# Who adds the causal mask in layer 0: TensorE for the row units, VectorE for the column units

### What does this kernel compute?

```python
dt = softplus(dt + dt_bias); A = -exp(A_logs); da = exp(dt * A); dtx = dt[..., None] * xh
def step(h, inp):                        # over L = 4096 positions
    da_t, dtx_t, B_t, C_t = inp
    h = da_t[..., None, None] * h + dtx_t[..., None] * B_t[:, :, None, :]
    y_t = einsum('bhpn,bhn->bhp', h, C_t)
    return h, y_t
y = ys + Ds[None, None, :, None] * xh
```

### What does the change do?

For the row units TensorE writes the mask as before. For the column units its two mask matmuls (512 and 256 columns) are gone, the first head product of each region starts the accumulation, and VectorE adds the mask in place in PSUM, one instruction of 128x768. It does so after the state updates and before the multiplication of C in its own order, raises a new semaphore, and ScalarE's exponential of a column unit waits for that semaphore.

```diff
@@ TensorE, b_prepare
             at0, at1 = bank(("b.prepare", u, 1)), X.bank(("b.prepare", u, 0))
-            mm(at0[:, :], K.ONEB, K.NEGB[:, :].unsqueeze(1).to_broadcast([128, 4, 128]), True, False)
-            mm(at1[:, 0:256], K.ONEB, K.NEGB[:, :].unsqueeze(1).to_broadcast([128, 2, 128]), True, False)
+            if k == 0:
+                mm(at0[:, :], K.ONEB, K.NEGB[:, :].unsqueeze(1).to_broadcast([128, 4, 128]), True, False)
+                mm(at1[:, 0:256], K.ONEB, K.NEGB[:, :].unsqueeze(1).to_broadcast([128, 2, 128]), True, False)
...
-                t = mm(out, rl[:, 1, q:q + 128], rl[:, 0, q:q + 128], False, True)
+                t = mm(out, rl[:, 1, q:q + 128], rl[:, 0, q:q + 128], k == 1, True)
@@ ScalarE, b_prepare
-        ac.wait_ge(*X.at("b_decay", u + 1))
+        if u % 2:
+            ac.wait_ge(*X.at("b_causal", u // 2 + 1))
+        else:
+            ac.wait_ge(*X.at("b_decay", u + 1))
@@ VectorE, new
+    def b_prepare(u, p):
+
+        if p == 1 and u % 2:
+            d = K.PU[:, 1, 0:768].rearrange("p (h t) -> p h t", h=6)
+            v.wait_ge(*X.at("b_decay", u + 1))
+            tt(d, d, K.NEGB[:, :].unsqueeze(1).to_broadcast([128, 6, 128]), ADD).then_inc(S["b_causal"], 1)
```

More of the change, by code:

```diff
@@ L333 @@
 COMPUTE = ("a_turn a_xT a_proj a_rows a_tproj a_tk a_img a_bc a_skip a_pair "
-           "b_dve b_fill b_act b_soft b_pe b_dx b_decay b_exp pe_bank act_copy b_mix b_ce b_st b_zero b_state b_y b_ysum "
+           "b_dve b_fill b_act b_soft b_pe b_dx b_decay b_causal b_exp pe_bank act_copy b_mix b_ce b_st b_zero b_state b_y b_ysum "
            "c_z c_silu c_yr c_out c_xo c_h c_hact c_hs c_mlp c_x1 "
@@ L1792, in h_gates @@
             tt(o, o, K.GATE[i % 2][:, strip(j)], MUL).then_inc(S["h_g"], 1)
-    do = {"a.begin": a_begin, "a.conv": a_conv, "b.setup": b_setup, "b.mix": b_mix,
+    do = {"a.begin": a_begin, "a.conv": a_conv, "b.setup": b_setup, "b.prepare": b_prepare, "b.mix": b_mix,
           "b.out": b_out, "b.add": b_add, "c.begin": c_begin, "c.gate": c_gate, "c.outp": c_outp, "c.mlp2": c_mlp2,
```

### What does the profiler show before the change?

How to read it: one execution, slowest core, us unless ns; L and a number is a source line. 1 busy time by engine, 2 the same in 40 slices (tenths; PEclk the granted TensorE clock), 3 DMA queues, 4 the chain that set the end, 5 groups by cost and what they waited for, 6 DMA issues and landing times. The chain is left out here.

```text
span 2334.4 us, 29878 instructions; the slowest of 8 cores (2291.5 to 2334.4 us)
## 1 busy us (share of the span) xinstructions
PE 1804.6 (77%) x10022; PEld 777.6 (33%) x10116; DVE 1691.3 (72%) x1339; ACT 1211.0 (52%) x1987; POOL 1477.6 (63%) x754
## 2 busy tenths in 40 slices
PE   6996999999998846777656766646787787776778
PEld 3553677744433312222212111111222222222425
DVE  3775566611134435879879999899999998988993
ACT  3663333323455646857747656545545544544542
POOL 2564677600000215978868888788888888887982
PEclk9997899999998978879878877777988998878877
DMA  3212222200101155666665665766665477578562
GB/s 102 77 52 78 78 69 78 62 18 27 41 21 41 45 114 146 165 165 165 170 159 149 179 160 139 185 152 138 155 153 147 124 173 180 138 175 186 133 148 82
DMA packets 149630, 278.16 MB, mean 119 GB/s; under 512 B 32124, under 2 KB 81384, under 8 KB 149480
## 3 DMA queue, kind: packets, MB, share of 16 engines
q1 hardware_dynamic: 149480, 276.25, 46.6%
HBM read 204.61 MB, written 70.98 MB: 118 GB/s over the span
## 5 line engine op out<-in xcount | busy, mean ns | idle before, releaser
L1914 POOL TENSOR_TENSOR SC<-SC,BRS 128x1024 f32<-128x1024 f32 x384 | 900.8, 2358 | 230.9 <-PE PY L712 113.7
L1763 DVE TENSOR_TENSOR_SCAN SC<-SC,CR,PU 128x1024 f32<-128x1024 f32 x245 | 574.9, 2347 | 75.4 <-ACT SC L1124 45.2
L712 PE MATMUL PU<-PTS,SELB 128*128 128x512 bf16 x594 | 219.3, 447 | 356.2 <-DVE SC L1763 318.1
L1124 ACT ACTIVATE SC<-SC,A 128x1024 f32<-128x1024 f32 x329 | 375.2, 1142 | 145.6 <-DMA SC<-dld 145.6
L1538 DVE TENSOR_TENSOR PU<-PU,BRS 128x1024 f32<-128x1024 f32 x329 | 397.8, 1209 | 41.8 <-PE PU L712 41.5
L712 PE MATMUL PY<-SC,CB 128*32 128x256 f32 x3072 | 282.1, 449 | 0.9 <-ACT YS L1124 0.4
L712 PEld LDWEIGHTS PU<-PTS,SELB 128*128 128x128 bf16 x658 | 52.6, 103 | 540.0 <-issue 532.9
L1763 DVE TENSOR_TENSOR_SCAN SC<-SC,PU 128x1024 f32<-128x1024 f32 x84 | 192.1, 2287 | 37.1 <-ACT SC L1124 27.5
L1883 POOL TENSOR_TENSOR RB<-RB,BRS 96x504 f32<-96x504 f32 x8 | 10.0, 1251 | 297.0 <-ACT BRS L1124 297.0
L712 PE MATMUL PB<-RA,PX 96*128 96x512 f32 x288 | 170.1, 681 | 2.5 <-issue 1.9
L1860 POOL TENSOR_TENSOR RB<-RB 128x768 f32<-128x768 f32 x64 | 116.1, 1851 | 68.9 <-ACT RB L1124 68.9
(11 more groups left out here) (297 smaller groups left out, 3195.6 us busy)
## 6 DMA issues: line engine op xcount, KB each, us to landing
SC<-dld SPq DMA_DIRECT2D x192, 512.0 KB, 5.7
BRS<-bcd SPq DMA_DIRECT2D x64, 512.0 KB, 9.7
PTS<-ptd SPq DMA_DIRECT2D x288, 64.0 KB, 4.3
ptd<-RA SPq DMA_DIRECT2D x22, 576.0 KB, 4.1
yd<-YS SPq DMA_DIRECT2D x96, 128.0 KB, 3.8
tkd<-RB SPq DMA_DIRECT2D x32, 230.0 KB, 2.7
RA<-tkd SPq DMA_DIRECT2D x32, 230.0 KB, 2.8
RA<-tkd SPq DMA_DIRECT2D x64, 115.0 KB, 2.8
```

The lines of the kernel that those rows point to most:

```text
L712: return nc.tensor.matmul(out, w, x, start=start, stop=stop, skip_group_check=True)
L1124: return ac.activation(out, in_, f, **kw)
L1763: v.tensor_tensor_scan(h, a, x, 0.0 if first else K.CR[:, gi:gi + 1], MUL, ADD).then_inc(S["s_scan"], 1)
L1914: po.tensor_tensor(K.HC[:, w % NHC, :], K.H[:, w % NH, :], K.BR[:, (w // 24) % NBR, 1, w % 2, :], MUL).then_inc(S["s_mulC"], 1)
```

### How long did it take before?

| what | before |
|---|---|
| median of 3 runs | 2325.0 us |
| the profiled execution's own time | 2336.22 us |
| its span (slowest of 8 cores) | 2334.4 us |
| granted TensorE clock, mean of that core | 0.858 |
| layer 0's scan in that trace | 237 to about 460 us |

### What happened to the run time?

Slower: a run takes 1.0% more time than it did.

The change made the kernel slower: 2346.47 us median of 4 runs (2337.34 to 2359.89) against 2323.69 us (also 4 runs), a ratio of 1.0103 with a 95% interval of 1.0072 to 1.0135. Measured once more beside the experiments, the same kernel took 2341.75 us against 2325.99 us, ratio 1.0039 (1.0011 to 1.0067). The forecast was 2324 us, within 2315 to 2330.

A forecast was written before the change was run, and what follows sets the result against it. A loop through VectorE's state updates, TensorE's B-C product and output, and VectorE's taking of that output was held to bound the round; 0 in steady rounds and about -1 us at the start gave 2324 us, range 2315 to 2330.

The forecast's parts named there:

- TensorE's stream: Scan of layer 0: if it were the true bound, 32 x 0.33 us give -10.6 us, 2314 us; faster by over 0.2%: 0.27.
- the two matmuls save nothing at the full clock: Column unit's mask matmuls, 0.33 us a round, end ahead of TensorE's product waiting for VectorE; counted as nothing at full clock.
- Nothing of this is on the loop: VectorE's addition, the column exponential from 351.01 to about 351.9 and GpSimd's later product: 0 in the steady rounds.
- GpSimd's product moves by 0.4 us into its idle time: Behind the column unit's later exponential, GpSimd's product was to start 0.4 us later at no cost to the round.
- The addition at 0.95 us: VectorE's new mask addition behind the state updates: 768 columns estimated at 0.95 us, from 1.21 us for 1024.
- about 0.4: VectorE's C product was to use about 0.4 us of its gap, so 0.9 us stay free beside the addition.
- the gap of 2.23 us: VectorE's idle time between the state updates' end at 350.91 and the row unit's output at 353.47; room for the addition.
- The clock: Only the first two rounds ran at the lower clock, where TensorE bounds; removed matmuls save about 1 us there in all.
- The strongest way to slower: Late exponential holds GpSimd's product, or longer addition pushes the output sum: 0.3 us in 32 rounds, +10 us, 2335 us; 0.13.

### Why was the prediction wrong?

The main cause of the measured outcome: the scan of layer 0 became 12 us longer (228.9 to 241.0 us, median of 8 cores; 212.9 to 225.9 us behind its first two rounds), in two parts. About 6 us come from the addition: it makes ScalarE's exponential of the column unit late, GpSimd's product on it starts 0.2 us later, and VectorE's product with C, which is held until GpSimd ends, makes every round 0.2 us longer. About 7 us are a lower granted clock of TensorE that came with the removed matmuls: behind the first two rounds it dropped to its lower level again and again ("drops" below), or stayed at 0.81. With the mask kept on TensorE and the addition made as well, the scan behind the first two rounds took 218.7 us and no core had a drop; with the matmuls removed and no addition it took 212.5 us on the core that kept the full clock, and 216.7 us as the median, six cores being at a clock of 0.81; with both, 225.9.

Point by point:

- That TensorE's stream does not bound the round, and that the two matmuls save nothing at the full clock: right. With the two matmuls removed and no addition made, a round took 6.76 us against 6.74.
- "Nothing of this is on the loop", said of the addition and of the later exponential and GpSimd product behind it: wrong, and this step failed first. The prediction drew the loop as VectorE's state updates, TensorE's product and output, VectorE's output sum, with GpSimd beside it and free time to spare. It did not read the row behind the output sum. VectorE's product with C for the column unit takes 0.6 us when it starts ahead of GpSimd, but took 1.50 us in the kernel before and ended 0.49 us after GpSimd's product. GpSimd's two products (3.61 us) were therefore on the loop. With half of GpSimd's column product left out, that C product took 1.03 us and about half of the rounds fell from 6.74 to between 6.3 and 6.5 us; the others waited for a DMA, so that the average round stayed the same.
- "GpSimd's product moves by 0.4 us into its idle time": the shift was right in kind, though about 0.2 us: the second product, which had followed the first without a pause, now started 0.16 us behind its end. But it was not idle time. A full-clock round went from 6.74 to 6.95 us. ScalarE made late by a filler copy, with nothing new on VectorE, gave the same 6.94 us.
- The addition at 0.95 us, estimated from the 1024-column product: it took 1.17 us as the median of 32, 0.95 us at least. (Moved behind the row unit's C product it took 0.95 us in every round.) The C product behind it, "about 0.4": it took 1.79 us where GpSimd's product had started 0.37 us before it. So the gap of 2.23 us filled up. This by itself cost nothing: the round was the same without the gap (6.96 us with the addition and all matmuls) and with it (6.94 us with ScalarE made late).
- The clock: the prediction counted it only for the first two rounds. It took the freed TensorE time as neutral, and so put the larger part of the loss at nothing. With the change the granted clock dropped to 0.50 (1.2 GHz) for some microseconds in 7 of the 29 rounds behind the first two on core 0, and a round with a drop took 8.57 to 8.95 us; on two other cores a steady 0.81 took the place of most drops and cost as much. With the two matmuls back and the addition kept, the round at the full clock was as long (6.96 us) and core 0 had no drop in any of the 29: the two kernels differ in those matmuls alone. The other traces bear it out: the two traces of the change have drops there on all 16 cores and the two other kernels without the column units' mask matmuls on seven of 16 cores; the four kernels with these matmuls have none on 32. The Trainium skill says in "TensorE: Matmul & The Clock Gate" (Part 1, What's actually happening) that the clock depends on how busy the engine has been of late; the pair of traces agrees.
- The strongest way to slower was named, the late exponential that holds GpSimd's product, at 0.3 us a round. The mechanism is the one found, measured at 0.2 us a round, but slower by over 0.2% had a chance of only 0.13, and the clock was not among its terms. That its +10 us lies close to the 10 us by which the median core became slower is luck, as more than half of the scan's loss is the clock's.

The mutual hold of VectorE and GpSimd is told by the Trainium skill, "GPSIMD Engine Reference" (8. Key points): they share SBUF interfaces, with contention when VectorE's instruction has two SBUF inputs. The traces agree as far as they go: the C products read two SBUF tiles and are held (1.5 to 1.8 us for 0.4 to 0.6), while the output sum, with one input in PSUM, kept its 0.55 us beside a running GpSimd product, and so did the four state updates their 1.38 us where the addition stood behind the C product (elsewhere they hardly overlap with GpSimd's products). The mask addition has one input in PSUM too, yet took 1.1 to 1.25 us in most rounds of the change. A running GpSimd product alone does not do that: with the addition behind the C product it took 0.95 us in all rounds beside one. What does was not found. That the port is the cause was not isolated from other shared parts: shown is that one holds the other, and that the order of their starts decides who waits.

Of the first comparison's 22.8 us the scan explains 12. The same kernel measured again gave a ratio of 1.0039 (1.0011 to 1.0067), and the median core was 10 us slower (2308.4 to 2318.5 us). The other 11 us are put down to the slowest core's scatter; this is inferred from those numbers and not shown by an experiment of its own. Nor is it known why removing the two matmuls lowers the clock: the runs show that it does beside the addition, and no run puts other work in their place.

### What carries over to other kernels?

Before an instruction is put into an engine's gap, look at the durations behind the gap: nearly the same operation at 0.41 us in one place and 1.5 us in another is a wait that no list of waits shows, and its partner belongs to the loop. VectorE and GpSimd products in SBUF have to be placed by their start: put ahead of GpSimd's product the C product took 0.4 to 0.6 us, behind it up to 1.8 us, and moving the same addition behind the C product took 15 us off the scan. Work taken off TensorE in rounds that something else bounds is not always free: look at the granted clock round by round in both traces, on every core; here, with the addition in place, 0.33 us less work a round came with 7 us more in the scan. And when a round gets shorter, ask what arrives too late next: with half of GpSimd's column product left out the average round stayed nearly as it was, and TensorE waited for a DMA in about half of the rounds.

### What did the runs show of the hardware?

- The clock dropped to its lower level in a loop whose pauses of TensorE were all about 1 us or shorter, and 0.33 us of matmuls in each round decided whether it did. With them TensorE's longest pause in a steady round was 0.3 to 0.4 us, without them 0.62 to 0.76 us; yet with matmuls removed and no addition made, 0.4 to 0.5 us in nearly every round brought no drop on a core at the full clock, and a single pause of 1.4 us in the kernel before brought none either. The round behind a drop took 5.99 us, shorter than any steady one; in it the row unit's C product started ahead of GpSimd's product and took 0.42 us.
- Besides the drops, some cores were granted a steady 0.81 for 87 to 160 us of the scan: with all of TensorE's mask matmuls and VectorE's addition as well it was cores 2 and 3, where a round took 7.3 us against 6.96. Two windows of core 2:

```profile
core 2: us, PE busy (x) PEld busy (x) DVE busy (x) ACT busy (x) POOL busy (x), PEclk, DMA share, GB/s
300.00:301.00 1.00, 1.00 (x20) 1.00 (x18) 0.25 (x1) 0.23 (x2) 1.00 (x2) 0.81 0.02 3
301.00:302.00 1.00, 1.00 (x20) 1.00 (x16) 1.00 (x2) 0.00 (x0) 1.00 (x1) 0.81 0.02 3
```

  The Trainium skill, "TensorE: Matmul & The Clock Gate" (Part 1, Seeing it yourself), describes a current limit that grants 13/16 of the clock, which is 0.81, to a whole die. The value agrees; here two of a die's four cores had it. It fell on different cores in different kernels, with and without the mask matmuls, and in each of the five traces that have it on both of two neighbours (0 and 1, 2 and 3, 4 and 5, 6 and 7) or on neither. What sets it off was not found.
- The slowest of eight cores scatters more than such a change moves it: the kernel before ran from 2308 to 2340 us in the 23 runs of one chip that the ratios count, while the change's scan took 239.4 to 242.9 us on the 16 cores of its two traces.
